# A recommendation tower: thirteen tables instead of twelve gathered by one-hot matmuls, all of them split into float32r halves

### What is the reference?

```python
e = jnp.stack([tbl_0[ids[:, 0]], ..., tbl_25[ids[:, 25]]], axis=1)   # (2048, 26, 128) float32
combined = jnp.concatenate([e, r_dense_x[:, None, :]], axis=1)       # 27 features
interact = jnp.einsum('bfd,bgd->bfg', combined, combined)
z = interact[:, _TRIU_I, _TRIU_J]                                    # 351 pairs, i < j
h = jnp.concatenate([z, r_dense_x], axis=1)
h = jnp.maximum(h @ W_top1 + b_top1, 0.0)                            # 479 -> 512
h = jnp.maximum(h @ W_top2 + b_top2, 0.0)                            # 512 -> 256
y = h @ W_top3                                                       # 256 -> 1
```

### Which lines change?

Thirteen tables are hot instead of twelve, and thirteen features (instead of fourteen) are gathered, so 26 indirect DMAs instead of 28. No table is multiplied in float32 any more: all are split. Low halves are made in one piece, but for tables 0, 1 and 12, which are made in two. ScalarE rounds tables 0 and 1 between the copies of the spread ids. The last transposed group of each tile has one feature instead of two, and one group moves behind table 10's product.

```diff
-NHOT = 12
+NHOT = 13
...
-LOADS = [[0], [1], [2, 3, 4], [5, 6, 7], [8, 9], [10, 11]]
+LOADS = [[0], [1], [2, 3, 4], [5, 6, 7], [8, 9], [10, 11, 12]]
...
-NPAIR_HOT = NHOT // PAIR
+NPAIR_HOT = -(-NHOT // PAIR)
...
-NATIVE = [0, 1, 2]
-SPLIT = [3, 4, 5, 6, 7, 8, 9, 10, 11]
+SPLIT = list(range(NHOT))
...
-         ("O", 6), ("T", 0, 3), ("O", 7), ("O", 8), ("T", 1, 0), ("O", 9), ("T", 1, 1), ("O", 10), ("O", 11)]
+         ("O", 6), ("T", 0, 3), ("O", 7), ("O", 8), ("T", 1, 0), ("O", 9), ("O", 10), ("T", 1, 1), ("O", 11), ("O", 12)]
...
+        def low_parts(t):
+            half = NCH[t] // 2
+            return [(0, half), (half, NCH[t])] if t in (0, 1, NHOT - 1) else [(0, NCH[t])]
+
+        def lows_until(t):
+            return sum(len(low_parts(u)) for u in SPLIT if u <= t)
...
+            rounded = 0
             for j in range(NPAIR_HOT):
                 keep_behind(j)
-            rounded = 0
+                if j > 0 and rounded < PAIR:
+                    make_high(rounded)
+                    rounded += 1
...
             def make_low(t):
                 dve.wait_ge(table_hi, SPLIT.index(t) + 1)
                 wait_buffer(dve, t, NLOW)
-                half = NCH[t] // 2
-                for c in (slice(0, half), slice(half, NCH[t])):
+                for c in (slice(*part) for part in low_parts(t)):
                     nc.vector.tensor_tensor(low_of(t)[:, c, :], raw_of(t)[:, c, :],
                                             high_of(t)[:, c, :].bitcast(F32), ALU.subtract).then_inc(table_lo, 1)
...
                 for t in pair_tables(j):
-                    if t in SPLIT:
-                        make_low(t)
+                    make_low(t)
...
-                if FILLS[n][0] == "O" and t in NATIVE:
+                if FILLS[n][0] == "O":
                     for c in range(NCH[t]):
-                        last = nc.tensor.matmul(bank[:, 0:BLK], raw_of(t)[:, c, :], hot_chunk(t, c).bitcast(F32),
-                                                start=(c == 0), stop=(c == NCH[t] - 1))
-                elif FILLS[n][0] == "O":
-                    for c in range(NCH[t]):
-                        if c == NCH[t] // 2:
-                            pe.wait_ge(table_lo, 2 * SPLIT.index(t) + 2)
+                        if c in lows:
+                            pe.wait_ge(table_lo, lows_until(t) - len(lows) + lows.index(c) + 1)
                         nc.tensor.matmul(bank[:, 0:BLK], high_of(t)[:, c, :], hot_chunk(t, c),
                                          start=(c == 0), stop=False)
                         last = nc.tensor.matmul(bank[:, 0:BLK], low_of(t)[:, c, :], hot_chunk(t, c),
...
             for n in range(NEARLY):
-                if n == 2:
+                if n == 1:
                     pe.wait_ge(behind_ready, NPAIR_HOT)
                 fill(n)
```

More of the change, by code:

```diff
@@ L46 @@
 PAIR = 2
-NPAIR_HOT = NHOT // PAIR
-assert NHOT % PAIR == 0
+NPAIR_HOT = -(-NHOT // PAIR)
 NPLACE = 2
-NATIVE = [0, 1, 2]
-SPLIT = [3, 4, 5, 6, 7, 8, 9, 10, 11]
-assert sorted(NATIVE + SPLIT) == list(range(NHOT))
+SPLIT = list(range(NHOT))
+FIRST_READ = [0, 1, 2]
 NHIGH, NLOW = 5, 4
@@ L120, in pair_tables @@
 def pair_tables(j):
-    return range(PAIR * j, PAIR * (j + 1))
+    return range(PAIR * j, min(PAIR * (j + 1), NHOT))
 def hot_runs(j):
@@ L192, in build @@
         ident_sb, dense_t = (early_sb[:, EARLY_PARTS[name]] for name in ("ident", "dense_t"))
-        spare = raw[:, 0:CH0[len(NATIVE)], :].rearrange("p c e -> p (c e)")
+        spare = raw[:, 0:CH0[len(FIRST_READ)], :].rearrange("p c e -> p (c e)")
         SPARE_PARTS, spare_width = laid_out(h1=NH1 * BLK, z=DENSE * BLK, h2=NH2 * BLK)
-        assert spare_width <= CH0[len(NATIVE)] * P and NATIVE == LAID[0:len(NATIVE)]
+        assert spare_width <= CH0[len(FIRST_READ)] * P and FIRST_READ == LAID[0:len(FIRST_READ)]
         h1, z, h2 = (spare[:, SPARE_PARTS[name]].rearrange("p (k b) -> p k b", b=BLK) for name in ("h1", "z", "h2"))
@@ L209, in build @@
                     for k in range(NZBANK)] for s in range(NTILE)]
-        spread_bank = bank_of[0] + [bank_of[1][3], bank_of[1][2]]
+        spread_bank = bank_of[0] + [bank_of[1][3], bank_of[1][2], bank_of[1][1]]
         assert NPAIR_HOT <= len(spread_bank)
@@ L307, in _ @@
             sp.dma_start(weights_sb[:], d["weights"]).then_inc(weights_in, 16)
-            sp.wait_ge(table_lo, 2 * (SPLIT.index(W1_TABLES[-1]) + 1))
+            sp.wait_ge(table_lo, lows_until(W1_TABLES[-1]))
             sp.dma_start(w1_sb, d["w1"].rearrange("p (k h) -> p k h", h=H1)).then_inc(w1_in, 16)
@@ L381, in keep_behind @@
                 act.wait_ge(ids_spread, j + 1)
-                nc.scalar.copy(behind[:, PAIR * j:PAIR * (j + 1), :],
-                               spread_bank[j][:].rearrange("p (t b) -> p t b", b=BLK)).then_inc(behind_ready, 1)
+                ts = pair_tables(j)
+                nc.scalar.copy(behind[:, ts[0]:ts[-1] + 1, :],
+                               spread_bank[j][:, 0:BLK * len(ts)].rearrange("p (t b) -> p t b", b=BLK)
+                               ).then_inc(behind_ready, 1)
             def make_high(t):
@@ L458, in make_hot @@
                 if j >= NPLACE:
-                    dve.wait_ge(filled, FILL_OF[PAIR * (j - NPLACE) + PAIR - 1] + 1)
+                    dve.wait_ge(filled, FILL_OF[pair_tables(j - NPLACE)[-1]] + 1)
                 for c, ts, at in hot_runs(j):
@@ L512, in _ @@
                                         start=True, stop=True)
-                if k == PAIR - 1:
+                if t == pair_tables(j)[-1]:
                     last.then_inc(ids_spread, 1)
@@ L520, in fill @@
                     pe.wait_ge(hot_made, t // PAIR + 1)
[L521 to L524, removed]
+                    lows = [first for first, _ in low_parts(t)]
                 else:
```

### What did one profiled run look like?

One profiled execution on the slowest core, in us unless ns is written; L12 is line 12 of the kernel. 1 busy time (PEld: TensorE's weight loads), 2 busy tenths in 40 slices (PEclk: granted clock), 3 DMA queues, 4 the chain that ended last, 5 costly groups with the idle time before them and its releaser, 6 DMA issues.

```text
span 77.1 us, 1651 instructions; the slowest of 8 cores (75.2 to 77.1 us)
## 1 busy us (share of the span) xinstructions
PE 64.2 (83%) x644; PEld 58.4 (76%) x644; DVE 45.4 (59%) x126; ACT 38.6 (50%) x82; POOL 38.2 (50%) x56
## 2 busy tenths in 40 slices
PE   0019299999999999778998998859699999999990
PEld 0006077888889999677997897849499999999960
DVE  1064995060699799999999930009799971011130
ACT  3307700530693698993579631107999981110211
POOL 1037888877888887888888887720000000000000
PEclk9999999999999999999999999999999999999999
DMA  1799989999999999995111111210001000000000
GB/s 24 223 285 312 288 298 322 306 287 331 336 332 319 328 325 297 396 342 204 47 34 34 43 34 34 55 47 13 0 13 22 13 13 0 0 9 0 0 0 1
DMA packets 2840, 11.49 MB, mean 149 GB/s; under 512 B 1188, under 2 KB 1317, under 8 KB 2193
## 3 DMA queue, kind: packets, MB, share of 16 engines
q1 hardware_dynamic: 1882, 9.38, 37.9%
q0 software_dynamic: 896, 1.84, 8.6%
q10 hardware_dynamic: 55, 0.18, 1.0%
HBM read 11.29 MB, written 0.00 MB: 146 GB/s over the span
## 4 chain that ended last, share of the span: by engine, by line
PE 77%; issue 7%; DVE 5%; DMA 4%; ACT 3%
PE dots L533 18%; PE dots L539 12%; PE dots L541 11%; PE dots L552 11%; PE dots L563 9%; PE dots L545 5%; PE dots L571 5%; DMA ids_lim<-ids_cold 4%; DVE hot L461 4%; PE dots L561 3%; PE dots L566 2%; ACT embT L393 2%; PE dots L577 1%; PE dots L511 1%; ACT behind L382 1%
## 5 line engine op out<-in xcount | busy, mean ns | idle before, releaser
L349 POOL DMA_INDIRECT emb<-tbl,ids_ok x28 | 30.2, 1080 | 11.9 <-DVE ids_ok L447 4.6
L461 DVE TENSOR_SCALAR hot<-behind 128x512 fp32r<-128x512 f16 (+1 forms) x54 | 19.5, 433 | 5.0 <-PE dots L533 3.2
L539 PE MATMUL dots<-hot,tab_hi 128*128 128x256 f32 x82 | 20.6, 291 | 0.5 <-issue 0.5
L541 PE MATMUL dots<-hot,tab_lo 128*128 128x256 f32 x82 | 19.9, 282 | 0.0
L539 PEld LDWEIGHTS dots<-hot,tab_hi 128*128 128x128 f32 x82 | 15.6, 191 | 0.9 <-issue 0.9
L541 PEld LDWEIGHTS dots<-hot,tab_lo 128*128 128x128 f32 x82 | 15.7, 191 | 0.0
L533 PE MATMUL dots<-hot,raw 128*128 128x256 f32 x48 | 13.7, 452 | 1.5 <-DVE hot L461 1.5
L471 DVE TENSOR_TENSOR tab_lo<-raw,tab_hi 128x640 fp32r<-128x640 f32 (+1 forms) x18 | 12.6, 758 | 2.8 <-ACT tab_hi L388 2.8
L533 PEld LDWEIGHTS dots<-hot,raw 128*128 128x128 f32 x48 | 10.9, 232 | 4.0 <-DVE hot L461 2.0
L393 ACT COPY embT<-dots 128x256 f32<-128x256 f32 x12 | 7.6, 633 | 11.9 <-PE dots L541 5.5
L388 ACT CAST tab_hi<-raw 128x1280 fp32r<-128x1280 f32 (+1 forms) x9 | 10.8, 1200 | 5.2 <-DMA raw<-hot_tables 5.2
(11 more groups left out here) (31 smaller groups left out, 45.1 us busy)
## 6 DMA issues: line engine op xcount, KB each, us to landing
raw<-hot_tables SPq DMA_DIRECT2D x2, 1280.0 KB
raw<-hot_tables SPq DMA_DIRECT2D x1, 1664.0 KB
raw<-hot_tables SPq DMA_DIRECT2D x1, 1536.0 KB, 11.7
raw<-w SPq DMA_DIRECT2D x1, 1536.0 KB
raw<-hot_tables SPq DMA_DIRECT2D x2, 512.0 KB, 4.1
weights_sb<-weights SPq DMA_DIRECT2D x1, 516.0 KB
emb<-tbl,ids_ok POOLq DMA_INDIRECT x28
early_sb<-early SPq DMA_DIRECT2D x1, 192.0 KB
```

The lines of the kernel that those rows point to most:

```text
L349: nc.gpsimd.indirect_dma_start(emb[s][:, n, :], None, cold_tables[n], bass.IndirectOffsetOnAxis(ids_ok[:, s, n:n + 1], 0),).then_inc(gathe ...
L461: last = nc.vector.tensor_scalar(hot[j % NPLACE][:, BLK * at:BLK * (at + len(ts))].rearrange("p (t b) -> p t b", b=BLK), behind[:, ts[0]:t ...
L539: nc.tensor.matmul(bank[:, 0:BLK], high_of(t)[:, c, :], hot_chunk(t, c), start=(c == 0), stop=False)
L541: last = nc.tensor.matmul(bank[:, 0:BLK], low_of(t)[:, c, :], hot_chunk(t, c), start=False, stop=(c == NCH[t] - 1))
```

### How long did it take before?

| what | us |
|---|---|
| median of 3 runs (lowest, highest) | 79.57 (79.22, 79.64) |
| profiled execution, its time | 79.27 |
| its span on the slowest core | 77.1 |
| spans of the 8 cores | 75.2 to 77.1 |
| TensorE busy (matmul) | 64.2 |
| VectorE busy | 45.4 |
| ScalarE busy | 38.6 |
| GpSimd busy | 38.2 |

### Faster or slower?

Change in run time: +5.4%.

The kernel after takes 83.89 us (median of 4 runs) against 79.54 us before: a ratio of 1.054 with a 95% interval of 1.050 to 1.059. It is slower by 4.4 us, where 79.2 us had been forecast. One of its four runs, 86.53 us, fell in a slower state, in which the cores of one die show a lower granted clock; the other three took 83.64 to 84.03 us, and the ratios leave such runs out. Its profiled execution took 83.75 us; the span of the slowest core is 81.7 us against 77.1 us.

The account below looks back on a forecast made before the run. VectorE was taken to set the pace from 20 us: 2.2 us at the front and 1.1 us more, less the thirteenth table, start the interaction 0.25 us earlier; with 0.2 us from the last eviction, 79.2 us, range 77.9 to 80.5.

Parts of the forecast that it names:

- The fewer gathers themselves save nothing: they weren't last.: GpSimd's gathers: two fewer were put at no gain, since the gathers did not come last.
- VectorE sets its pace.: From 20 us VectorE paces TensorE's chain, running with one short wait to 44.98 us; matmuls follow each low half.
- Near 17.8 us the third hot pair starts: VectorE's front: the pair follows two low halves after table 2's at 15.5 us, against 19.97 us before; 2.2 us gained.
- Low halves made in one piece and the vanished wait give some 1.1 us more.: VectorE: whole low halves and the loss of its one short wait gain some 1.1 us beyond the front's 2.2 us.
- The thirteenth table: Added VectorE work: ten compares, estimated 2.2 us, and a low half of 1.5 us.
- TensorE's own saving: TensorE's front: a split eight-chunk table takes sixteen matmuls of 0.12 us, 1.9 us, against 3.46 us in whole precision.
- The way to a slower end that had been named: Whole low halves cost what two halves did, front gains only 1.5 us: interaction 1.2 us later, 80.5 us; slower 0.33.
- the front: Start of the kernel up to the third hot pair on VectorE: 2.2 us gained, 1.5 us in the slower case.
- 48.3 us: Forecast start of the interaction on TensorE, 0.25 us earlier, after three tables at 2.4 us, a transpose group and an eviction.
- 0.2 us had been put down: Last gather group: one feature instead of two saves some 0.2 us in its eviction.

### Why was the prediction wrong?

The main cause: TensorE stands still at transposed groups whose gathers have not landed. With only the groups moved one to two tables further back in TensorE's order the kernel took 80.70 us instead of 83.89 us, 1.8% over the kernel before instead of 5.4%; that is about 3 of the 4.4 us lost. The chain of it, on the slowest core: GpSimd ends the twelfth gather some 2 us later than before; TensorE waits 4.42 us for the group that needs it, the third of the first tile; tables 6 and 7, ready by 31 us, stand behind it; ScalarE can't empty them and rounds table 9 late; VectorE, which sets the pace, idles 3.88 us. With the rounding moved ahead of it the kernel took 83.27 us, since the same wait then came through the one-hot buffers.

The forecast, step by step:

- "The fewer gathers themselves save nothing: they weren't last." This is the step that failed: the only place where the forecast looks at the gathers, and it puts them at nothing. It asked only whether the last gather sets the end, and left out that each group of gathers has a place in TensorE's order; the runs showed a wait of 4.42 us there, and some 3 us of the time. Before, the third group had no wait on the core that was read, but a gap of 0.8 to 1.9 us on five of the other seven: no slack was left. And it took GpSimd's pace as given, although the change fills the idle time of VectorE, beside which the gathers had been shortest (0.96 us on average, against 1.13 us beside compares): of a core's first twelve gathers 2.9 on average met an idle VectorE before, 0.4 after.
- "VectorE sets its pace." Right, and it stays right once the groups are moved back: on the slowest core VectorE then runs from the third hot pair to the last low half (19.48 to 47.41 us) without an idle stretch.
- "Near 17.8 us the third hot pair starts", that is VectorE's compares for tables 4 and 5. It started at 19.51 us, a gain of 0.46 us where 2.2 had been worked out. This term was mis-sized by 1.7 us, apart from the wait for gathers: with the groups moved back the pair started at 19.48 us. The term rested on the load with table 2 landing at 14.4 us, the earliest of eight cores: before, ScalarE first rounded a table of that load at 14.4 to 16.3 us, after, at 14.9 to 16.8 us. One core's landing time had been taken for that of all, and the slowest core of the kernel after had 16.15 us.
- "Low halves made in one piece and the vanished wait give some 1.1 us more." With the groups moved back VectorE went from the third to the sixth hot pair in 17.51 us against 18.37 us before: 0.9 us, so the size was about right. In the kernel as made it was buried under the wait. There even the opposite paid: with every low half in two pieces the kernel took 82.35 us, about 1.5 us less: the twelfth gather ended 0.7 us earlier, and the way from the sixth hot pair to the interaction was 0.6 us shorter.
- The thirteenth table: 2.2 and 1.5 us of VectorE had been put down, 2.36 and 1.55 us were measured. Right. It isn't the main cause: with twelve tables, all split, the kernel still took 83.07 us. The interaction started 2.2 us earlier, but the third group waited all the same, and the last gathers, two more, held up the last group between two parts of the interaction.
- TensorE's own saving was right too (0.12 us a matmul at the full rate) and worth nothing, as it had been put: TensorE was not the limit. What it gained it spent waiting for gathers, and behind that idle time the granted clock was 0.50 (1.2 GHz), so that table 6 cost 1.5 us more.
- The way to a slower end that had been named, whole low halves without gain and 1.5 us at the front, gave 80.5 us. The front did fall short by more, but the wait for gathers was not among the ways named.

What is left with the groups moved back, 1.8% over before (1.3% with the low halves in two pieces as well), is read from the rows and isolated only in part. On the slowest cores the sixth hot pair (tables 10 and 11) starts 1.35 us earlier than before (36.99 against 38.34 us), 4.0 us more lie between it and the interaction, and 1.65 us come back behind that. That is 1.0 us of span. In the means of the cores the stretch from that pair to the interaction is 3.65 us longer (14.21 against 10.56 us): the thirteenth table makes about 2.3 us of it (in the kernel as made the stretch was 13.85 us, with twelve tables 11.6 us) and whole low halves some 0.7 us; the rest is open. That fewer gathers and a smaller last group give back the 1.65 us, by leaving TensorE fewer gaps, is argued and not shown. Against the forecast the interaction is 2.9 us late even here (51.20 us against 48.3 us), 1.7 us of it from the front; that the time comes out only 1.5 us above the forecast is luck, since 1.65 us come back behind the interaction's start where 0.2 us had been put down.

### What carries over to other kernels?

A consumer with a fixed order (TensorE's queue, ScalarE's queue) makes every input it meets a deadline: before making other stages faster or busier, list when each late input lands and how much slack its place in the order has, on all cores and not on the one profiled. A gap that has been filled on one engine may have been another engine's fast time. And when a wait is removed at one place, look at once where it comes out next: here ScalarE's rounding and the one-hot buffers were two doors to the same wait.

### What did the runs show of the hardware?

What a gather costs GpSimd depends on what VectorE does meanwhile. Each gather of the eight cores was set beside VectorE's timeline. Before, 54 of 224 ran while VectorE was idle and took 0.96 us on average; those beside compares alone took 1.13 us, beside low halves and compares 1.15 us (at most 1.64 us). After, only 10 of 208 met an idle VectorE; beside low halves and compares they took 1.33 us (at most 2.24 us), and with the low halves in two pieces again 1.18 us (at most 1.45 us). So a gather beside longer low halves took longer, and a VectorE without gaps left few short ones. How much of the 2.2 us by which the twelfth gather is late comes from the filled gaps was not isolated; the pieces of the low halves account for 0.7 us.

The Trainium skill, "SBUF — State Buffer", section "Who interferes with whom", has this as an exclusive lock on a port pair that VectorE and GpSimd share. The numbers agree in kind. The same section infers that a two-input VectorE operation of this kind doesn't hold up the making of a gather's descriptors. Here gathers beside low halves alone took 1.13 us on average and up to 1.95 us, against 0.96 us beside an idle VectorE. That speaks against the inference only if the descriptors are what is held up; a gather also reads its row numbers from SBUF, and which part of it is held up no run here shows.
